# First softmax batch's projection, rotation and values interleaved with the last batch of gated attention

### What is the reference?

```python
h = tok_ref(x, ...)                                  # 16 x 250 rows of 192, the 175 best rows of each batch kept
h = h + attn_ref(layernorm(h), w_key, w_value, ...)  # gated attention: 8 heads of 64, a decayed sum in place of softmax
h = h + ffn_ref(layernorm(h), ...)

def ffn_ref(x):                                      # 12 query heads, 3 key/value heads of 64
    qkv = rms_norm(x, norm1_w) @ w_qkv
    q, k, v = split(qkv); q, k = apply_rope(q), apply_rope(k)
    attn = softmax(where(causal, q @ k.T / sqrt(64), min))
    h = x + (attn @ v) @ w_out
    return h + moe_ffn(rms_norm(h, norm2_w))         # 16 experts, the best 2 of each row
```

### Which lines change?

The transpose, the four projections and the values of softmax batch 0 are put between the score units of the last gated batch on TensorE. They no longer use the bank `proj`, which that batch needs for its retrieval, but `TX1` (transpose and values), `Q1A` and `Q1B` (projections), which have no further use in the last gated batch. VectorE, ScalarE and GpSimd take the matching work at the matching places. On GpSimd, `rms_rows(1)` goes from behind the rotations of batch 0 to the place before them. On VectorE, the closing of gated batch B-2 goes behind all six scaled units as before, with two rotations' products between them.

```diff
@@ -579,8 +579,6 @@
             ch.leave(B // 2 - 4)
             body(B - 2, 0, B - 3, B - 1, None)
             pool.memset(ones_b[:], 1.0).then_inc(s_w2b, 1)
-            body(B - 1, 1, B - 2, None, None)
-            ch.settle()
@@ -657,10 +655,14 @@
                 batch(2 * i + 1, 2 * i, None if last else 2 * i + 2, None if last else 2 * i + 3, group, gu, 1)
 
             rms_rows(0)
-            for n in range(NGR):
-                rotate(0, n)
+            rms_rows(1)
+            rotate(0, 0)
+            rotate(0, 1)
+            body(B - 1, 1, B - 2, None, None)
+            ch.settle()
+            rotate(0, 2)
+            rotate(0, 3)
             norm2(B - 1, 1)
-            rms_rows(1)
             pair(0, first=True)
             pair(1)
             pair(2, 0, 0)
@@ -760,17 +762,14 @@
             with act.Fori(0, B // 2 - 1) as i:
                 body(2 * i + 1, 1, 2 * i + 2)
                 body(2 * i + 2, 0, 2 * i + 3)
-            body(B - 1, 1, None)
-
-
-            def xrT_copy(b, u):
+            def xrT_copy(b, u, src=proj):
                 act.wait_ge(s_xTp2, b + 1)
-                act.copy(xrT[:, u], proj[0:C, 0:2 * S].rearrange("p (c t) -> p c t", c=2)).then_inc(s_xrT, 1)
-
-            def val_copy(b, u):
+                act.copy(xrT[:, u], src[0:C, 0:2 * S].rearrange("p (c t) -> p c t", c=2)).then_inc(s_xrT, 1)
+
+            def val_copy(b, u, src=proj):
 
                 act.wait_ge(s_vproj, b + 1)
-                act.copy(val[:, u], proj[0:T, 0:2 * VW].rearrange("p (h v) -> p h v", h=2)).then_inc(s_val, 1)
+                act.copy(val[:, u], src[0:T, 0:2 * VW].rearrange("p (h v) -> p h v", h=2)).then_inc(s_val, 1)
 
             def exponent(b, s, e):
@@ -827,8 +826,9 @@
                 act.activation(ex2[:], top2[:], ACT.Exp).then_inc(SM["ex"], 1)
 
             act.wait_ge(s_w2b, 2)
-            xrT_copy(0, 0)
-            val_copy(0, 0)
+            xrT_copy(0, 0, TX1)
+            val_copy(0, 0, TX1)
+            body(B - 1, 1, None)
 
             def earlier(b, prev, s, lag):
@@ -1141,17 +1141,13 @@
             dve.tensor_copy(before_b[:], before[:])
             dve.tensor_copy(ident_b[:], ident[0:T, 0:T]).then_inc(s_w2b, 1)
             dve.tensor_copy(run[:], region[:])
-            body(B - 1, 1, B - 2, B - 3, None)
-            close1(B - 1, 1)
-            stats2(B - 1, 1)
-
-
-            def rope(b, n):
+
+            def rope(b, n, src=proj):
 
                 x, w, k = (1, KW, n % 2) if GROUPS[n] == NKV else (0, QW, n % 2)
                 dve.wait_ge(s_proj, NGR * b + n + 1)
                 wait(dve, s_rot, NGR * b + n - 1)
-                src = proj[0:w, 0:2 * S].rearrange("p (a t) -> p a t", a=2)
+                src = src[0:w, 0:2 * S].rearrange("p (a t) -> p a t", a=2)
                 dve.tensor_tensor(turn_c[0:w, k], src, turn[0:w, x, 0, :].unsqueeze(1).broadcast_to([w, 2, S]), ALU.mult)
                 dve.tensor_tensor(turn_s[0:w, k], src, turn[0:w, x, 1:3, :], ALU.mult).then_inc(s_turn, 1)
@@ -1245,10 +1241,20 @@
                     dve.tensor_copy(slot[:, gu], slot_f[:]).then_inc(SM["slot"], 1)
 
 
-            rope(0, 0)
-            rope(0, 1)
-            rope(0, 2)
-            rope(0, 3)
+            decayed(B - 1, 1, 0)
+            decayed(B - 1, 1, 1)
+            rope(0, 0, Q1A)
+            decayed(B - 1, 1, 2)
+            rope(0, 1, Q1B)
+            for k in range(3, NU1):
+                decayed(B - 1, 1, k)
+            close1(B - 2, 0)
+            stats2(B - 2, 0)
+            rope(0, 2, Q1A)
+            rope(0, 3, Q1B)
+            rows2(B - 3, 1)
+            close1(B - 1, 1)
+            stats2(B - 1, 1)
 
             def batch(b, u, prev, prev2, nxt, nxt2, group=None, gu=0):
                 for s in range(NPU):
@@ -1481,31 +1487,31 @@
-            def transpose_xr(b):
+            def transpose_xr(b, dst=proj):
 
                 pe.wait_ge(s_xr, b + 1)
                 wait(pe, s_val, b)
                 for c in range(2):
                     for h in range(2):
-                        ins = pe.transpose(proj[0:C, c * S + h * T:c * S + h * T + T], xr[:, h, c * C:(c + 1) * C], ident[0:T, 0:T])
+                        ins = pe.transpose(dst[0:C, c * S + h * T:c * S + h * T + T], xr[:, h, c * C:(c + 1) * C], ident[0:T, 0:T])
                 ins.then_inc(s_xTp2, 1)
 
-            def project2(b, u, n):
+            def project2(b, u, n, dst=proj):
 
                 g = GROUPS[n]
                 lo, w = NKV * QW if g == NKV else g * QW, KW if g == NKV else QW
                 for half in range(2):
                     for c in range(2):
-                        ins = pe.matmul(proj[0:w, half * S:(half + 1) * S], w3[:, c, half * (NKV * QW + KW) + lo:half * (NKV * QW + KW) + lo + w],
+                        ins = pe.matmul(dst[0:w, half * S:(half + 1) * S], w3[:, c, half * (NKV * QW + KW) + lo:half * (NKV * QW + KW) + lo + w],
                                         xrT[:, u, c, :], start=c == 0, stop=c == 1)
                 ins.then_inc(s_proj, 1)
 
-            def values(b, u):
+            def values(b, u, dst=proj):
 
                 lo = 2 * (NKV * QW + KW)
                 for h in range(2):
                     for c in range(2):
-                        ins = pe.matmul(proj[0:T, h * VW:(h + 1) * VW], xrT[:, u, c, h * T:(h + 1) * T], w3[:, c, lo:lo + VW],
+                        ins = pe.matmul(dst[0:T, h * VW:(h + 1) * VW], xrT[:, u, c, h * T:(h + 1) * T], w3[:, c, lo:lo + VW],
                                         start=c == 0, stop=c == 1)
                 ins.then_inc(s_vproj, 1)
@@ -1647,16 +1653,30 @@
 
 
 
-            body(B - 1, 1, None)
             pe.wait_ge(s_w2b, 2)
+            pe.wait_ge(s_xT1, B)
+            transpose_xr(0, TX1)
+            scores(B - 1, 1, 0)
+            scores(B - 1, 1, 1)
+            pe.wait_ge(s_xrT, 1)
+            pe.wait_ge(s_q1, 2 * B)
+            project2(0, 0, 0, Q1A)
+            scores(B - 1, 1, 2)
+            project2(0, 0, 1, Q1B)
+            scores(B - 1, 1, 3)
+            values(0, 0, TX1)
+            scores(B - 1, 1, 4)
+            pe.wait_ge(s_turn, 1)
+            project2(0, 0, 2, Q1A)
+            scores(B - 1, 1, 5)
+            pe.wait_ge(s_turn, 2)
+            project2(0, 0, 3, Q1B)
+            retrieve(B - 1, 1, 0)
+            retrieve(B - 1, 1, 1)
             output(B - 1, 1)
-            transpose_xr(0)
-            pe.wait_ge(s_xrT, 1)
-            for n in range(NGR):
-                wait(pe, s_turn, n)
-                project2(0, 0, n)
             pe.wait_ge(s_turn, NGR)
-            values(0, 0)
+            pe.wait_ge(s_val, 1)
+            pe.wait_ge(s_p1, NU1 * B)
             pe.wait_ge(s_h1, B)
             pair(0, first=True)
             pair(1)
```

### What does the profiler show before the change?

The page is one execution under the profiler, slowest core; times in us unless marked ns, Lnnn a source line. Parts: engine busy times, 40 slices in busy tenths (PEclk is TensorE's granted clock), DMA queues, the critical chain, the costliest instruction groups (busy, mean ns, idle before and its releaser), DMA issues.

```text
span 1037.1 us, 22442 instructions
## 1 busy us (share of the span) xinstructions
PE 874.8 (84%) x6232; PEld 661.6 (64%) x6233; DVE 548.6 (53%) x1734; ACT 413.4 (40%) x1490; POOL 403.0 (39%) x537
## 2 busy tenths in 40 slices
PE   0039998999859999999998999998359999999993
PEld 0027887888647788777786778776226555555552
DVE  4385864545424667676776677765523233233331
ACT  3121111211114566665565566655024444444441
POOL 2154871433321232353545263633523333333343
PEclk9999997999955999998999899997669999999997
DMA  3421227000011122222222211220273222222220
GB/s 100 136 81 51 62 80 257 0 0 0 4 32 30 29 57 58 67 71 75 73 63 74 69 51 35 53 56 23 62 246 45 44 43 40 42 44 42 42 35 3
DMA packets 69120, 61.56 MB, mean 59 GB/s; under 512 B 19476, under 2 KB 64769, under 8 KB 68437
## 3 DMA queue, kind: packets, MB, share of 16 engines
q1 hardware_dynamic: 53109, 48.07, 16.1%
q0 software_dynamic: 14784, 11.86, 7.0%
q10 hardware_dynamic: 1152, 0.80, 0.2%
HBM read 31.98 MB, written 17.26 MB: 47 GB/s over the span
## 4 chain that ended last, share of the span: by engine, by line
PE 38%; DMA 22%; SPq 17%; issue 9%; DVE 7%; POOL 3%; ACTq 1%; ACT 1%; POOLq 1%; DVEq 0%
DMA out<-ys,stream_rows 18%; SPq L447 9%; SPq L443 5%; PE proj L1499 4%; PE outp L1563 4%; PE sc L1397 4%; PE sc L1531 3%; PE o_bank L1443 3%; PE o_bank L1554 3%; PE sc L1420 3%; PE spare_bank L1542 2%; SPq L386 2%; PE misc L1420 2%; PE proj L1508 1%; DMA H<-sorted_d 1%
## 5 line engine op out<-in xcount | busy, mean ns | idle before, releaser
L689 POOL DMA_INDIRECT out<-ys,stream_rows x60 | 92.5, 1541 | 179.6 <-DVE ys L1355 122.1
L786 ACT ACTIVATE pr<-sc,shift 88x88 f32<-88x88 f32 (+1 forms) x384 | 137.1, 365 | 37.6 <-DVE shift L1164 33.2
L798 ACT COPY pT<-spare_bank 88x352 f32<-88x352 f32 x144 | 64.6, 449 | 129.0 <-PE spare_bank L1542 129.0
L1164 DVE TENSOR_REDUCE shift<-sc 88x2 f32<-88x176 f32 (+1 forms) x192 | 73.3, 421 | 55.4 <-PE sc L1531 50.9
L1499 PE MATMUL proj<-xrT,w 96*128 96x176 f32 (+1 forms) x512 | 98.2, 338 | 3.7 <-DVE turn_s L1156 3.1
L596 POOL TENSOR_TENSOR rot<-turn_c,turn_s 96x176 f32<-96x176 f32 (+1 forms) x64 | 38.4, 601 | 146.1 <-DVE turn_s L1156 63.7
L1355 DVE TENSOR_SCALAR ys<-sc,wv_ 128x192 f32<-128x192 f32 x60 | 25.1, 418 | 127.8 <-DMA out<-ys,stream_rows 127.3
L1499 PEld LDWEIGHTS proj<-xrT,w 96*128 96x128 f32 (+1 forms) x512 | 82.4, 197 | 9.2 <-DVE turn_s L1156 5.1
L1175 DVE TENSOR_TENSOR pr<-pr,rden 88x352 f32<-88x352 f32 x144 | 86.1, 624 | 3.3
L1734 PEld LDWEIGHTS sc<-wdn,hT 128*128 128x128 f32 x360 | 56.9, 189 | 42.6 <-issue 42.6
L1563 PE MATMUL outp<-wout,oT 128*88 128x192 f32 x384 | 83.2, 358 | 0.4 <-ACT oT L806 0.4
(11 more groups left out here) (215 smaller groups left out, 1821.0 us busy)
## 6 DMA issues: line engine op xcount, KB each, us to landing
qT<-rot SPq DMA_DIRECT2D x384, 22.0 KB
stream_rows<-rows_d SPq DMA_DIRECT2D x60, 98.0 KB, 1.9
wgu<-in_wgu SPq DMA_DIRECT2D x9, 576.0 KB, 4.3
wdn<-in_wdn SPq DMA_DIRECT2D x2, 2304.0 KB, 11.3
kT<-rot SPq DMA_DIRECT2D x192, 22.0 KB
X<-in_x SPq DMA_DIRECT2D x4, 750.0 KB
wgu<-in_wgu SPq DMA_DIRECT2D x1, 2304.0 KB, 12.8
all_scores<-scores_d SPq DMA_DIRECT2D x4, 488.3 KB
```

Source lines behind the costliest of these rows:

```text
L689: pool.indirect_dma_start(out=out.rearrange("b t d -> (b t) d"), out_offset=bass.IndirectOffsetOnAxis(ap=xg[:, slot, D:D + 1].bitcast(I32) ...
L786: ins = act.activation(pr[:, s % 2, e, m * w:(m + 1) * w], sc3[0:T, (2 * s + e) % 3, m * w:(m + 1) * w], ACT.Exp, bias=shift[:, s % 2, e, ...
L1164: dve.tensor_reduce(shift[:, s % 2, e], src, AX, ALU.max, negate=True).then_inc(s_shift, 1)
```

### What were the times without the change?

| what | value |
|---|---|
| time, median of three runs | 1038.9 us (1035.81 to 1045.06) |
| profiled execution, its own time | 1038.91 us |
| its span | 1037.1 us |
| PE busy over the span | 874.8 us (84%) |
| VectorE, ScalarE, GpSimd busy | 548.6, 413.4, 403.0 us |
| mean granted TensorE clock | 0.932 |
| granted clock, 280 to 285 us | 1.00 |
| granted clock, 285 to 290 us | 0.58 |
| granted clock, 290 to 335 us | 0.50 |
| granted clock, 335 to 340 us | 0.80 |
| PE busy in 295 to 300 us | 0.00 of 5 us |
| SyncE's issues of batch 2's queries | 348.63 to 364.23 us |
| SyncE's issues of batch 3's keys | from 364.96 us |

### What was expected?

Where the change acts, the prediction took the kernel to wait for its placement transfers. Scoring some 15 us earlier, less 2 to 3 us for groups 1 and 2, left 13: 1038.9 - 13, about 1026; predicted 1025.5 us, range 1015 to 1033.

### Faster or slower?

New time over old: 0.988, so faster.

The kernel after the change took 1027.7 us (median of four runs, 1025.8 to 1028.9) against 1038.7 us before: a ratio of 0.988, with a 95% interval of 0.984 to 0.993. Run again, unchanged, beside new runs of before, it took 1022.0 us against 1040.6: a ratio of 0.9815 (0.976 to 0.987). The time fell by 1.2 to 1.9%. Runs more than 1.5% above the fastest of their own kernel are left out of the ratios. The profiled execution of after has a span of 1024.0 us, 13.1 less than before. Its own time is 1025.8 us.

A forecast was written before the change was run, and what follows sets the result against it.

The forecast's parts named there:

- The start of the placements: Turn from gated attention to softmax batch 0: first rotation at about 271.2, kT issues at 272.3, 10 us earlier.
- The start of scoring: Softmax batch 0: TensorE scores from near 286.7, some 15 us earlier; groups 1 and 2 cost 2 to 3 us.
- What is added on the path: Last gated batch: nothing added; extra work between score units falls on engines that wait there anyway.
- The term that was mis-sized: the clock: TensorE's clock around softmax batches 0 to 2: up to 21 us gain if it stays at 2.4 GHz.
- The likeliest case: Turn into the softmax stage: 15 us earlier scoring less 2 to 3 us, so 13 us should remain.
- the upper case: Softmax batch 2: if the clock stays at 2.4 GHz through the shorter pause, the gain is up to 21 us.
- the prediction's earliest by the queue: Batch 2's kT transfers in SyncE's queue: earliest start 295.5 + 23.3, about 319, against 340.2 before.
- The gain lasts because SyncE issues without a pause from batch 2 on: Softmax stage from batch 2's kT transfers (340.2 before): SyncE issues without pause, so the rest moves with this start.
- The rows of batch 1 made early: GpSimd before softmax batch 0: rows already made let TensorE score when group 0 lands, instead of at 302.5.
- The way to the other side: Softmax batches 1 and 2: clock stays low past 360, a full batch costs some 15 us more, kernel near 1042.
- the prediction's own sum: Whole kernel: 1038.9 - 13, given as about 1026; the stated prediction was 1025.5 us.

### Why was the prediction right, and where a term was mis-sized?

Main cause, as measured: SyncE's queue of placement transfers starts 10.0 us earlier against the untouched work before it (11.9 us behind the close of the third-last gated batch in place of 21.9). By itself this is worth about as much at batch 2: with GpSimd's rows of softmax batch 1 made late again, the placements started just as early and batch 2's keys came 9.4 us earlier than before. With these rows ready in time TensorE waits 2.7 us at most in place of 8.7, its clock is back after 14 us, and the lead is 20.5 us at batch 2 (59.2 in place of 79.8). It is then kept to the last batch (395.6 in place of 416.0). With all compute moved as in the change and only the placements held back by 11.9 us, the lead was gone (79.3) and the kernel took 0.998 of the time before (0.993 to 1.003). From the same close to the end of the program, the two profiles of the kernel after took 760.0 and 760.1 us, the one of before 776.7.

- **The start of the placements.** The prediction had the first rotation at 271.2 and the first key issues at 272.3, 10 us earlier. Measured, with the 3.55 us taken off by which that whole execution ran later: 271.2 and 272.3. Right.
- **The start of scoring.** Forecast: some 15 us earlier, with 2 to 3 us lost again as the second and third unit wait for groups 1 and 2. Measured with the same correction: first unit 15.1 us earlier (291.02 against 302.55), third unit 12.5 (301.05 against 310.01). Right.
- **What is added on the path.** Forecast: nothing. The gated stage itself did become longer: its last batch closes 23.8 us behind the third-last in place of 16.4. That is hidden, as scoring waits for the placements until 27.0, the last 1.7 us of it idle. Right, with little to spare.
- **The term that was mis-sized: the clock.** The likeliest case had the low stretch as long as before and so 13 us in all; 21 us were named only for a clock that stays up. The clock did fall, at about 293, but came back at about 307, after some 14 us in place of 51. So the way from batch 1's keys to batch 2's took 23.4 us, the queue's own time, not 32.0. The lead in the turn was 20.5 us (19.0 in a second profile), near the upper case: batch 2's keys at 319.7 with the correction, where the prediction's earliest by the queue was 319. Three runs price this term: with the pause of the kernel before filled by matmuls that nobody reads, the same way took 24.6 us, with the clock low for some 7 us of it in place of 29; with the next batch's rows made late again, TensorE was idle for 8.7 us, the clock stayed low until about 332, and it took 31.3 us; and with the waits of the kernel after filled as well, it took 24.2, with the queue issuing without a gap. So in the turn the queue, not the clock, is the limit that is left.
- **The gain lasts because SyncE issues without a pause from batch 2 on.** The gain lasted: from batch 2's keys to batch 15's it took 336.2 us before and 336.3 after, and 334.1 to 337.3 in all eight profiles. The reason is not shown. In that stretch the queue issued for 94% of the time and waited for GpSimd's rotations now and then, and TensorE was busy for 97% (before) and 96% (after) of it; no run separates which of the two sets the pace.
- **The rows of batch 1 made early.** The prediction treated this as one condition for the start of scoring. It is worth 11.1 us of the lead inside the change, but 3.3 us in the kernel before, where the placements come too late to make use of it.
- **The end of the stage.** Not forecast: from the last key issues to the last rows it took 65.7 us in place of 60.1, in both profiles of the kernel after. It goes with the clock: the mean granted clock of this stretch was 0.80 in place of 0.86. Over all eight profiles it took 59.8 and 60.1 us at 0.89 and 0.86, 62.5 and 63.8 at 0.84, and 65.7 to 66.8 at 0.80 and 0.79. Whether the change causes it is not settled: a kernel without the interleaving, with only the rows early, had 66.8, and no run changed the clock there alone.
- **The way to the other side**, a clock that stays low past 360, did not happen; it read 1.00 from 310 on.

That the total came within 2 us of 1025.5 is partly luck. The forecast gain was 13 us and the two profiles differ by 13.1. But that is a lead 7.5 us larger than forecast, less 5.7 us at the end, plus 1.9 in the rest of the program, less 3.55 us lost ahead of the change. The last 3.55 go with a low-clock stretch of that one execution, between 80 and 100 us, which the second profile of the same kernel does not have. Measured again, the kernel took 18.6 us less than before (1022.0 against 1040.6), 5.6 more than forecast. The predicted 1025.5 is itself 0.4 below the prediction's own sum, 1038.9 - 13 = 1025.9, without a reason given.

The Trainium skill's page "TensorE: Matmul & The Clock Gate", section "Loop structure matters more than you think", says that a long wait for a transfer between matmuls lets the clock drop and that the work behind it then runs cold. The traces agree: with a wait of 12.92 us for placements, in the kernel that held them back, the clock fell at about 294 and was back only at about 342. The section "Part 1: The HAM clock gate" of the same page of the Trainium skill says that the clock returns soon once the engine is kept busy. Here it did not: with TensorE busy in all 5.00 of 5 us it read 0.50 in each stretch of 5 us from 305 to 335 of the kernel before; the measurement decides.

### What carries over to other kernels?

Where one queue of small transfers stands at the start of a stage, and what follows keeps its distance from it (here 334.1 to 337.3 us over thirteen batches), bring forward the chain to its first issue, and then look for what holds the second and third batch's issues. Making inputs early is worth little until the wait in front of them is gone, and then it can be worth more than the move itself (3.3 and 11.1 us here). Put two profiles on a common, untouched row before you subtract: here 3.55 us of difference lay ahead of the change, and once they were taken out, two measurements that seemed to disagree (ratios of 0.988 and 0.982) came to 760.0 and 760.1 us. The Trainium skill's page "DMA: Bandwidth & Descriptors", section "Issuing engines are not separate DMA queues", says that issuing from more engines saves only the issue time, "which is usually small relative to the DMA itself". In the turn of this kernel the issue time is the limit: 12 key transfers hold the queue for 7.59 us, 0.63 us each, while the DMA engines are 0.14 busy.

### What did the runs show of the hardware that was not expected?

- A low clock can outlast TensorE's waits by far. In the kernel before, the clock fell at about 286, with TensorE busy for 2.90 of the 5 us around it; TensorE resumed at 301.5 after its idle 8.71 us, and the clock was back at about 337; with the placements held back, it resumed at 302.9 and the clock was back at about 342; with the late rows, at 298.1 and about 332. In the kernel after, TensorE never stood idle for more than 2.7 us in the turn (3.34, 2.30 and 3.83 of 5 us busy), and the clock, once fallen, was back 14 us later; in its second profile it was low from about 288 to 308. What decides between a short and a long low stretch is not shown.
- Matmuls whose result nobody reads kept the clock at 1.00 through the same waits, in the kernel before and in the kernel after. In the kernel before it was low again for some 7 us later on, behind 5 us without them in which TensorE was busy for 3.94.
- The same kernel before varied from 1031.9 to 1047.3 us in 22 runs. A difference between executions shows in the gated stage, in code that is the same in all kernels: its third-last batch closed at 259.35 to 260.45 us in the three profiles whose granted clock from 80 to 100 us was 1.00, and at 264.00 to 265.71 us in the five where it was 0.66.
